# Graph attention with a mixture of experts: 26 score tiles of a step in seven groups in place of eight

### Which function is being tuned?

```python
# x: 3327 x 256, adj: 3327 x 3327 of 0 and 1; 8 heads of 64
def attention(node_matrix, adjacency_matrix):
    adj = jnp.maximum(adjacency_matrix, jnp.eye(n))
    keys    = jnp.einsum('nj,hjk->hnk', node_matrix, Wks)
    queries = jnp.einsum('nj,hjk->hnk', node_matrix, Wqs)
    values  = jnp.einsum('nj,hjk->hnk', node_matrix, Wvs)
    atts = jnp.einsum('hqk,hmk->hqm', queries, keys) / key_dim ** 0.5
    atts = atts - 1e+16 * (1.0 - adj)[None, :, :]
    atts = softmax(atts, axis=-1)
    return jnp.einsum('hqm,hmk,hko->qo', atts, values, Wo)

x = x + attention(layernorm(x), adj)
x = x + mixture_of_8_experts_top_2(layernorm(x))
```

### What was edited?

Attention's groups become 4, 4, 4, 4, 4, 3, 3 tiles. With an odd number of groups a buffer is chosen by the count of groups over all steps (`half_of`), no longer by the group's number in its step. The maximum blocks go two to a slot; in slot 5, where the row turn runs, one goes behind the second and one behind the third score tile. GpSimd still takes groups 1 and 3, which now have four tiles each. Besides, the loops of the engines in `project` and `mix` that the diff shows are written out in Python in place of hardware loops. The arithmetic is the same.

```diff
--- before.py
+++ after.py
@@ -60,17 +60,17 @@
 LOADS = ((0, 5), (5, 10), (10, CHUNKS))
 
 
-GROUPS = [4, 3, 3, 3, 3, 3, 3, 4]
+GROUPS = [4, 4, 4, 4, 4, 3, 3]
 FIRST = [sum(GROUPS[:g]) for g in range(len(GROUPS))]
 NG = len(GROUPS)
-assert sum(GROUPS) == TILES and NG % 2 == 0
+assert sum(GROUPS) == TILES
 MAXCOLS = 512
 MAXBLOCKS = -(-N // MAXCOLS)
 PIECE = 2 * N // H
 
 
-WITH_GROUP = {6: (2, range(0, 1)), 7: (2, range(1, 3)), 8: (2, range(3, 5)), 1: (1, range(5, 7)),
-              2: (1, range(7, 9)), 3: (1, range(9, 11)), 4: (1, range(11, 13)), 5: (1, range(13, 14))}
+WITH_GROUP = {5: (2, range(0, 2)), 6: (2, range(2, 4)), 7: (2, range(4, 6)), 1: (1, range(6, 8)),
+              2: (1, range(8, 10)), 3: (1, range(10, 12)), 4: (1, range(12, 14))}
 assert 2 * MAXBLOCKS == 14
 POOL_GROUPS = (1, 3)
 DVE_GROUPS = tuple(g for g in range(NG) if g not in POOL_GROUPS)
@@ -80,7 +80,7 @@
 
 def by_twos(eng, body):
 
-    with eng.Fori(0, CHUNKS // 2) as two:
+    for two in range(CHUNKS // 2):
         for i in range(2):
             body(two * 2 + i, i)
 
@@ -100,7 +100,7 @@
         s, work, std, stats = self.s, self.work, self.std, self.stats
         for (first, end), sem in loaded:
             v.wait_ge(sem, 16)
-            with v.Fori(first, end) as c:
+            for c in range(first, end):
                 for u in range(2):
 
                     v.bn_stats(stats[:, c * 2 + u, :], self.src[:, c * 2 + u, :]).then_inc(s["stats"], 1)
@@ -180,7 +180,7 @@
 
     for c in range(2):
         whole(c, c)
-    with eng.Fori(0, TURNS) as two:
+    for two in range(TURNS):
         for i in range(2):
             use(two * 2 + i, i, [lambda part=part: part(two * 2 + i + 2, i) for part in prepare])
     use(CHUNKS - 3, (CHUNKS - 3) % 2, [lambda part=part: part(CHUNKS - 1, 0) for part in prepare])
@@ -263,7 +263,7 @@
 
             for c in range(2):
                 normal.turn(sp, c, c)
-            with sp.Fori(0, TURNS) as two:
+            for two in range(TURNS):
                 for i in range(2):
                     normal.turn(sp, two * 2 + i + 2, i)
                     store_chunk(two * 2 + i)
@@ -437,6 +437,10 @@
                     nxt = c % 2 if pair < PAIRS - 1 else None if last else 1 - c % 2
                     pair_of_steps(c * H + pair * 2, c, pair, c % 2, nxt, last)
 
+        def half_of(s, g):
+
+            return (s * NG + g) % 2
+
         def wait_low_half(eng, s, g):
 
             groups, done = (POOL_GROUPS, pool_lo_done) if g in POOL_GROUPS else (DVE_GROUPS, lo_done)
@@ -510,8 +514,8 @@
             g.memset(neg[:, :, :], 0.0).then_inc(const_p, 1)
             g.memset(lift[:, :], -MASKED).then_inc(const_p, 1)
 
-            def low_half(s, group):
-                cols, i = GROUPS[group] * C, group % 2
+            def low_half(s, u, group):
+                cols, i = GROUPS[group] * C, half_of(u, group)
                 g.wait_ge(probs_done, s * NG + group + 3)
                 g.tensor_tensor(prob_hl[:, i, LO, 0:cols], prob[:, i, 0:cols], prob_hl[:, i, HI, 0:cols],
                                 ALU.subtract).then_inc(pool_lo_done, 1)
@@ -520,7 +524,7 @@
                 for u in range(2):
                     s = step + u
                     for group in POOL_GROUPS:
-                        low_half(s, group)
+                        low_half(s, u, group)
                     o = out_sb[:, u]
                     g.wait_ge(out_copied, s + 3)
                     g.wait_ge(stored, (s - u) * 8 + 16)
@@ -559,7 +563,8 @@
                 n = s * NG + g
                 cols = GROUPS[g] * C
                 v.wait_ge(probs_done, n + 3)
-                v.tensor_tensor(prob_hl[:, g % 2, LO, 0:cols], prob[:, g % 2, 0:cols], prob_hl[:, g % 2, HI, 0:cols],
+                i = half_of(s, g)
+                v.tensor_tensor(prob_hl[:, i, LO, 0:cols], prob[:, i, 0:cols], prob_hl[:, i, HI, 0:cols],
                                 ALU.subtract).then_inc(lo_done, 1)
 
             def invert(s, u):
@@ -592,7 +597,7 @@
                 mend(0, 0, b, (H // 2, H, H + H // 2))
                 block_max(0, 0, b)
             row_max(0)
-            for g in (6, 7, 8):
+            for g in (5, 6, 7):
                 for b in WITH_GROUP[g][1]:
                     block_max(1, 0, b)
             low_half(0, 0)
@@ -610,7 +615,7 @@
                             if beyond and (ahead + u) % 2 == 0:
                                 mend(c + 1, nxt, b)
                             block_max(s + ahead, nxt if beyond else parity, b)
-                        if g == 5 and more:
+                        if g == 4 and more:
                             row_max(s + 1)
                         if g in DVE_GROUPS:
                             low_half(s, g)
@@ -645,9 +650,10 @@
                 cols = GROUPS[g] * C
                 a.wait_ge(scores_done, n + 2)
                 wait_low_half(a, *((s, g - 2) if g > 1 else (s - 1, g - 2 + NG)))
-                a.activation(prob[:, g % 2, 0:cols], scores[:, g % 2, 0:cols], ACT.Exp)
+                i = half_of(s, g)
+                a.activation(prob[:, i, 0:cols], scores[:, i, 0:cols], ACT.Exp)
                 a.wait_ge(used, n + 1)
-                a.activation(prob_hl[:, g % 2, HI, 0:cols], scores[:, g % 2, 0:cols], ACT.Exp).then_inc(probs_done, 1)
+                a.activation(prob_hl[:, i, HI, 0:cols], scores[:, i, 0:cols], ACT.Exp).then_inc(probs_done, 1)
 
             def copy_out(s, u):
                 a.wait_ge(used, s * NG + NG + 2)
@@ -674,7 +680,7 @@
                     s = step + u
                     more = u == 0 or nxt is not None
                     for g in range(1, NG):
-                        if g == 6 and more:
+                        if g == 5 and more:
                             row_copy(s + 1, 1 - u)
                         exponents(s, g)
                         if g in (1, 3) and not last:
@@ -715,7 +721,7 @@
                     pe.wait_ge(row_done, s * 2 + 4)
                     pe.wait_ge(q2_in[u], 8 * (s - u) + 16)
                     pe.wait_ge(k2_in[u], 8 * (s - u) + 16)
-                o = scores[:, g % 2, i * C:(i + 1) * C]
+                o = scores[:, half_of(s, g), i * C:(i + 1) * C]
                 pe.matmul(o, K[:, h, t * P:(t + 1) * P], Q[:, parity, h, :], start=True, stop=False)
                 pe.matmul(o, K2[:, u, t * P:(t + 1) * P], Q2[:, u, :], start=False, stop=False)
                 last = pe.matmul(o, identb[:, :], masks[parity][:, 1, t * C:(t + 1) * C], start=False, stop=True)
@@ -732,9 +738,9 @@
                 for tile in range(2):
                     at = slice(i * C + tile * P, i * C + (tile + 1) * P)
 
-                    pe.matmul(outp[:, u, tile, 0:VW], prob_hl[:, g % 2, HI, at], V[:, t, h, :],
+                    pe.matmul(outp[:, u, tile, 0:VW], prob_hl[:, half_of(s, g), HI, at], V[:, t, h, :],
                               start=(t == 0 and tile == 0), stop=False, skip_group_check=True)
-                    last = pe.matmul(outp[:, u, tile, 0:DK + 1], prob_hl[:, g % 2, LO, at], V[:, t, h, 0:DK + 1],
+                    last = pe.matmul(outp[:, u, tile, 0:DK + 1], prob_hl[:, half_of(s, g), LO, at], V[:, t, h, 0:DK + 1],
                                      start=False, stop=(t == TILES - 1), skip_group_check=True)
                 if i == GROUPS[g] - 1:
                     last.then_inc(used, 1)
@@ -747,11 +753,11 @@
             for b in range(2 * MAXBLOCKS):
                 max_block(0, 0, 0, b)
             row_turn(0)
-            for g in (6, 7, 8):
+            for g in (5, 6, 7):
                 for b in WITH_GROUP[g][1]:
                     max_block(1, 1, 0, b)
-                for i in range(GROUPS[g - 7]) if g > 6 else ():
-                    score(0, 0, 0, 0, g - 7, i)
+                for i in range(GROUPS[g - 6]) if g > 5 else ():
+                    score(0, 0, 0, 0, g - 6, i)
 
             def pair_of_steps(step, c, pair, parity, nxt, last):
                 def the_step(ahead):
@@ -768,23 +774,23 @@
                     for g in range(1, NG + 1):
                         ahead, blocks = WITH_GROUP.get(g, (0, ()))
                         other = the_step(u + ahead)
-                        if g == 6 and the_step(u + 1):
+                        if g == 5 and the_step(u + 1):
                             row_turn(s + 1)
 
-                        def max_blocks():
-                            for b in blocks if other else ():
+                        def max_blocks(first, end):
+                            for b in blocks[first:end] if other else ():
                                 if b == 0 and ahead + u == 2:
                                     beyond = nxt != parity
                                     pe.wait_ge(q_in, 32 * (PAIRS * (c + 1) + 1) if beyond else 32 * (PAIRS * c + pair + 2))
                                 max_block(other[0], other[2], other[3], b)
 
-                        if g != 6:
-                            max_blocks()
```

(12 more changed lines are left out.)

### What did one profiled run look like?

One profiled execution on the slowest core, in us unless ns is written; L12 is line 12 of the kernel. 1 busy time (PEld: TensorE's weight loads), 2 busy tenths in 40 slices (PEclk: granted clock), 3 DMA queues, 4 the chain that ended last, 5 costly groups with the idle time before them and its releaser, 6 DMA issues. The chain is left out here.

```text
span 2377.6 us, 63082 instructions
## 1 busy us (share of the span) xinstructions
PE 2109.2 (89%) x23837; PEld 1718.9 (72%) x23838; DVE 1920.0 (81%) x4444; ACT 1769.1 (74%) x2572; POOL 725.4 (31%) x614
## 2 busy tenths in 40 slices
PE   3959999999999999999999999999999956517993
PEld 2636888888888888888888888888878844416882
DVE  4638999999999999999999999999999938573444
ACT  2447989898998989898998989898998843403441
POOL 3002223232322223232222323222232339105771
PEclk9978999999999999999999999999999979558997
DMA  5772233323333333332333233332332145405666
GB/s 138 177 211 64 77 97 82 99 80 86 97 84 91 83 90 85 96 91 75 99 82 98 79 87 97 84 91 79 95 83 53 29 165 182 121 0 112 152 147 212
DMA packets 190092, 240.82 MB, mean 101 GB/s; under 512 B 78752, under 2 KB 146080, under 8 KB 189600
## 3 DMA queue, kind: packets, MB, share of 16 engines
q1 hardware_dynamic: 177488, 207.87, 32.8%
q0 software_dynamic: 8832, 26.22, 3.7%
q10 hardware_dynamic: 3536, 3.41, 0.4%
HBM read 141.09 MB, written 29.49 MB: 72 GB/s over the span
## 5 line engine op out<-in xcount | busy, mean ns | idle before, releaser
L648 ACT ACTIVATE prob<-scores 128x768 f32<-128x768 f32 (+1 forms) x832 | 726.4, 873 | 41.3 <-PE scores L721 26.1
L719 PE MATMUL scores<-Q,K 128*128 128x256 f16 x2704 | 737.9, 273 | 0.2 <-ACT prob_hl L650 0.2
L720 PE MATMUL scores<-Q,K 128*128 128x256 f16 x2704 | 737.6, 273 | 0.0
L650 ACT ACTIVATE prob_hl<-scores 128x768 f16<-128x768 f32 (+1 forms) x832 | 730.0, 877 | 0.0
L562 DVE TENSOR_TENSOR prob_hl<-prob,prob_hl 128x768 f16<-128x768 f32 (+1 forms) x624 | 651.9, 1045 | 59.9 <-ACT prob_hl L650 59.9
L735 PE MATMUL outp<-V,prob_hl 128*128 128x129 f16 x5408 | 586.8, 222 | 3.8 <-DVE prob_hl L562 2.1
L737 PE MATMUL outp<-V,prob_hl 128*128 128x65 f16 x5408 | 563.9, 194 | 0.0
L549 DVE CUSTOM_DVE_ANT_0 ring<-ring,mask 128x512 f32<-128x512 f32 (+1 forms) x784 | 499.0, 672 | 64.2 <-PE ring L698 58.0
L735 PEld LDWEIGHTS outp<-V,prob_hl 128*128 128x128 f16 x5408 | 487.9, 97 | 39.2 <-POOL prob_hl L516 9.5
L698 PE MATMUL ring<-K,Q 128*128 128x512 f16 (+1 forms) x1456 | 476.9, 370 | 39.2 <-ACTq L665 24.5
L737 PEld LDWEIGHTS outp<-V,prob_hl 128*128 128x128 f16 x5408 | 483.2, 98 | 7.1
(11 more groups left out here) (181 smaller groups left out, 1960.0 us busy)
## 6 DMA issues: line engine op xcount, KB each, us to landing
K<-K SPq DMA_DIRECT2D x104, 416.0 KB, 4.0
stage<-in_adj SPq DMA_DIRECT2D x97, 416.0 KB, 3.3
stage<-in_adj_t SPq DMA_DIRECT2D x97, 416.0 KB, 4.3
stage<-in_we POOLq DMA_DIRECT2D x16, 512.0 KB, 5.1
q_dram<-qk SPq DMA_DIRECT2D x52, 128.0 KB, 2.4
K<-qk SPq DMA_DIRECT2D x52, 128.0 KB, 2.5
Q<-q_dram SPq DMA_DIRECT2D x104, 64.0 KB, 3.3
att_dram<-att SPq DMA_DIRECT2D x52, 128.0 KB, 2.2
```

What stands on the lines that cost most here:

```text
L648: a.activation(prob[:, g % 2, 0:cols], scores[:, g % 2, 0:cols], ACT.Exp)
L650: a.activation(prob_hl[:, g % 2, HI, 0:cols], scores[:, g % 2, 0:cols], ACT.Exp).then_inc(probs_done, 1)
L719: pe.matmul(o, K[:, h, t * P:(t + 1) * P], Q[:, parity, h, :], start=True, stop=False)
L720: pe.matmul(o, K2[:, u, t * P:(t + 1) * P], Q2[:, u, :], start=False, stop=False)
```

### What were the times without the change?

| | before |
|---|---|
| median of three runs | 2380.11 us (2379.12 to 2381.13) |
| the profiled execution | 2379.3 us, span 2377.6 us |
| granted TensorE clock, mean of the span | 0.951 |
| busy: TensorE matmul, VectorE, ScalarE, GpSimd | 2109.2, 1920.0, 1769.1, 725.4 us |

### What happened to the run time?

The edit cost 2.8% of the run time.

The changed kernel takes 2448.78 us (median; 2447.76 to 2449.5), against 2380.62 us for the kernel before in the same comparison. The ratio is 1.0283, with a 95% interval of 1.0266 to 1.0301: 68 us slower. The profiled execution has a span of 2447.3 us, at a mean granted TensorE clock of 0.945. The last output copy of attention starts at 1922.46 us before and at 1992.92 us in the changed kernel, so attention reaches to there.

What follows compares the result with a forecast made beforehand. TensorE's instruction order was taken to bound attention; most of 0.5 us ring stall a step goes, 0.15 to 0.25 us returns for GpSimd, leaving near 0.25 us, 26 us over 104 steps: 2355 us, between 2325 and 2388.

Steps and rivals of the forecast that it cites:

- VectorE's load: Attention, each step: VectorE's low halves fall from 6.27 to 5.58 us, as GpSimd takes eight tiles in place of six.
- the delay of GpSimd's chain: Attention, group 1: GpSimd's low half takes about 2.2 us and starts about 0.25 us later, 0.8 us later in all.
- the gain and the loss: Attention: most of 0.5 us ring stall a step goes, 0.15 to 0.25 us of stall returns; gain near 0.25 us.
- waits for ring banks: TensorE's weight loads in attention wait 0.98 us a step for VectorE; 0.5 us is real stall, most of it goes.
- new waiting for GpSimd: TensorE at group 1's weighing: arrives 0.66 us later, GpSimd 0.8 us later; 0.15 to 0.25 us a step of stall.
- The prediction's way to the other side: GpSimd's chain for groups 1, then 3, stalls TensorE 0.7 us a step; 0.2 us slower, near 2400 us; slower: 0.20.

### Why was the prediction wrong?

**The cause of the outcome.** The kernel became 68 us slower because attention's steps did. In 84 regular steps it was 0.38 us each (31.9 us): TensorE now waits 0.60 us for a GpSimd operation, where it had waited 0.43 us for ring banks ahead of it, and it has a new ring wait of 0.20 us later in the step. In 12 steps, one in each chunk but the last, it was 3.23 us each (38.8 us), through a mask that VectorE now wants before ScalarE has made it. TensorE stands 2.8 us for that, and in nine of the 12 its granted clock then fell to the lower level, which made these steps 1.6 us longer (21.1 us and not 19.5): 14.5 of the 38.8 us. Written-out loops, measured alone in the kernel before, gave 6.3 us back. These sum to 64.4 us; the rest lies in the first and last steps and the stages around them. With the GpSimd groups put back to three tiles the kernel took 2381.0 us, with the mask of the long steps made earlier 2414.7 us, and with both 2363.9 us, against 2448.8 as changed and 2380.6 before.

**What was right: VectorE's load and the delay of GpSimd's chain.** The prediction had VectorE's low halves fall from 6.27 to 5.58 us a step, and 5.56 us was measured. It had GpSimd's low half of group 1 end 0.8 us later in the step. Counted from the copy of the last step's output, it ended at 813.14 - 809.50 = 3.64 us before and at 804.12 - 799.69 = 4.43 us after, 0.79 us later: its start 0.30 us later behind longer exponentials (1.99 to 2.29 us), the operation itself 2.14 us in place of 1.65.

**The step that failed: the gain and the loss were summed as if they were apart.** The prediction took about 0.5 us a step of waits for ring banks, expected most of it to go, and set 0.15 to 0.25 us of new waiting for GpSimd against it. The size of the ring waits was about right. In the step looked at, TensorE's starts show 0.25 us of standing in slot 1, 0.18 in slot 2 and 0.05 in slot 4. But 0.43 us of these 0.48 lie *ahead* of the weighing of group 1, in the same stretch that ends with GpSimd's operation. In the timeline of TensorE's matmuls of the kernel before, the two blocks of slot 1 and of slot 2 and the score behind them:

```profile
809.30 0.74 PE L698 MATMUL ring<-K,Q 128*128 128x512 f16 x2
809.88 0.27 PE L719 MATMUL scores<-Q,K 128*128 128x256 f16 x1
...
811.57 0.77 PE L698 MATMUL ring<-K,Q 128*128 128x512 f16 x2
...
812.18 0.27 PE L719 MATMUL scores<-Q,K 128*128 128x256 f16 x1
```

From blocks to score this took 0.58 us and 0.61 us. The changed kernel, in the same view:

```profile
799.49 0.49 PE L704 MATMUL ring<-K,Q 128*128 128x256 f16 x2
799.81 0.27 PE L725 MATMUL scores<-Q,K 128*128 128x256 f16 x1
...
801.83 0.59 PE L704 MATMUL ring<-K,Q 128*128 128x512 f16 x2
...
802.26 0.27 PE L725 MATMUL scores<-Q,K 128*128 128x256 f16 x1
```

Here it took 0.32 us and 0.43 us: these ring waits did go. TensorE came to the weighing sooner for it, and stood there until GpSimd was done, 0.60 us in place of the 0.15 to 0.25 forecast. From the output's copy to this weighing a step took 3.68 us before (813.18 - 809.50) and 4.48 after (804.17 - 799.69): 0.80 us more, as GpSimd's chain did, for six more score matmuls that are worth 0.66 us. So 0.14 us is lost in this stretch and nothing gained. In the rest of the step, which should have become those 0.66 us shorter, it was 0.43 (12.87 to 12.44 us): the weighing of group 3 stands about 0.05 us, as much as slot 4's ring wait had been, and slot 6 has a new ring wait of 0.20 us, again in the timeline of the changed kernel:

```profile
811.66 0.80 PE L704 MATMUL ring<-K,Q 128*128 128x512 f16 x2
812.29 0.27 PE L725 MATMUL scores<-Q,K 128*128 128x256 f16 x1
```

This is 0.63 us from its two blocks to the score, where 0.43 is usual. Together 0.14 + 0.23 = 0.37 us, the growth of the step. So more than half of it lies at this wait for a ring bank, of a kind that the prediction expected to go.

**The step that was missing: the last mask piece of a chunk.** The prediction spoke of regular steps alone. The new table of blocks moved block 7, the first of a chunk's second query tile, from slot 2 to slot 1, and the last block from slot 5 to slot 4. Once in a chunk block 7 must wait for a mask piece that ScalarE makes only behind the exponentials of group 1. In slot 2 that wait had been 0.3 us, as VectorE's timeline of the kernel before shows; in slot 1 it is 1.9 us.

```profile
711.87 1.01 DVE L571 TENSOR_TENSOR mask<-mask,diag 128x128 bf16<-128x128 bf16 x1 [0.30 <-ACT mask L633]
```

The raising of the diagonal starts while GpSimd is in its low half, and takes 1.37 us where it had taken 1.01 (0.22 at the median of all raisings). When both mask pieces of that step were made ahead of the exponentials, the long step fell from 20.72 to 18.12 us and the kernel by 34 us, and the clock no longer fell.

**The rival that came nearer.** The prediction's way to the other side was GpSimd's chain for groups 1 and 3, ending 0.2 us a step slower, near 2400 us. It was the right mechanism for the regular steps, and its size of the wait, 0.7 us, was near the 0.60 + 0.05 us seen. It, too, lacked the new ring wait of 0.20 us, and it had nothing of the long step and its clock, so it came to about 20 us of loss where 68 were measured.

The Trainium skill says in "Perfetto Trace Analysis", section "Optimizing Scalar/DVE Operations", that where ScalarE and VectorE aren't saturated but cause bubbles on other engines, breaking up their instructions may let the work end sooner. No run here shows that for these two. A like case is GpSimd, 32% busy in the changed kernel: 1.64 us operations in place of 2.14 us went with the end of the waits for it (13.8 to 0.4 us in 300 us), though VectorE took two of its eight tiles over as well.

**What stays open.** Why the clock fell in nine of the 12 long steps and not in the other three is not shown: VectorE's raising of the diagonal began 3.12 us behind the copy and took 1.37 us in all 12. How much of the 0.38 us of a regular step would stay with the wait for GpSimd alone removed is not shown either, since groups of three tiles took the new ring wait of 0.20 us away with it and brought the old ones back. Nor was it settled why the written-out loops give 6.3 us. That removing both causes ends under the time before leaves 10.5 us (2374.4 with the loops alone, 2363.9 with the regrouping and both causes removed), but that kernel has another order of groups than the change, so this is the worth of a neighbour of the change and not of the change itself.

### What carries over to other kernels?

Before a wait is counted as a gain, look at whether another engine's result is due behind it in the same stretch and already just fits: then the time only moves to the next wait, as 0.43 us a step did here. A larger group saves handoffs, but lengthens the one operation of the slowest engine on the chain, so give that engine the small groups. And when work is moved to an earlier slot, check the rare iterations too (the end of a chunk, a switch of buffers): 12 steps of 104 cost more here than the other 92. A long stand can cost more than its own time: nine of these 12 had the lower clock behind it, 1.6 us each.

### What did the runs show of the hardware?

A short VectorE operation of two SBUF inputs ended only when a GpSimd operation beside it had ended. Raising a diagonal (128x128, bf16) took 0.22 us at the median. In the changed kernel the one in the long step began at 730.96 and took 1.37 us, to 732.33, while this GpSimd operation, in the timeline of that engine, ran until 732.25:

```profile
730.13 2.12 POOL L520 TENSOR_TENSOR prob_hl<-prob,prob_hl 128x1024 f16<-128x1024 f32 x1 [0.79 <-ACT prob_hl L656]
```

Before, such a raising took 1.01 us and ended at 712.88, 0.09 us behind a GpSimd low half that ended at 712.79. With the mask made early and GpSimd's groups of three tiles none took over 0.23 us. The Trainium skill states in "SBUF — State Buffer", section "Who interferes with whom", that a VectorE instruction with two SBUF inputs contends with a GpSimd instruction that reads SBUF, since its second input comes through the interface that both share; these rows agree with it. The delay is not always the whole overlap: with the mask of the long steps made earlier, a low half of VectorE (128x1024) began at 723.95, 0.35 us before a GpSimd low half ended (722.17 + 2.13 = 724.30), and took 1.43 us where 1.22 is usual.

It went the other way too: GpSimd's 128x128 addition, after the output's copy, took 1.01 us in a step of the kernel before, where it began at 810.04, 0.74 us before VectorE's low half of group 0 ended at 810.78. In a step of the changed kernel it began at 800.24, 0.21 us before that low half ended at 800.45, and took 0.48 us. In both it ended 0.27 us behind VectorE's operation. The means from 700 to 1000 us are 1.03 and 0.51 us.

TensorE's granted clock fell behind a stand. TensorE waited 2.82 us, until 733.18, with the clock at 1.00; from 734 to 736 it was at 0.50 while the score matmuls ran, 0.21 us apart where 0.11 is usual, and from 737 it was at 1.00 again. After a wait of 2.83 us until 595.22 it stayed at 1.00. With shorter waits in the long steps, in the three kernels where the mask was made earlier, GpSimd had groups of three tiles, or both, it stayed at 1.00 in all 12.
